# One packed table word a tile for the routed experts, instead of two or three table reads an engine

### What is the reference?

```python
probs = softmax(x @ gate_w)
topv, topi = jax.lax.top_k(probs, K)
for e in range(E):
    h = silu(x @ w1[e]) * (x @ w3[e])
    out = out + comb[:, e:e + 1] * (h @ w2[e])    # comb: topv at topi, 0 elsewhere
t = t + out + shared_or_base_expert(x)
```

### What does the change do?

`place` appends seven DVE operations that build, for each tile, one 32-bit word: bits 0 to 4 the ordinal, bit 5 whether the tile is new, bit 6 whether the next one is, from bit 7 the ordinal of the tile before. `step` on PE, ACT and DVE reads this word alone and takes it apart with register operations. SyncE's loop and the reads outside `step` stay as they were.

```diff
+        def expert_of(eng, l, i):
+            packed = table(eng, word, i, 128 * EXP[l]["e"] - 1)
+            return packed & 31, (packed >> 5) & 1, (packed >> 6) & 1, packed >> 7
...
# PE, step
-                        last_o, next_o = table(pe, ordi, i - 1, x["e"] - 1), table(pe, ordi, i + 1, x["e"] - 1)
+                        o, _, after, last_o = expert_of(pe, l, i)
+                        next_o = o + after
...
# ACT, step (DVE's step likewise)
-                        o, new = table(act, ordi, i, x["e"] - 1), table(act, newi, i, 1)
-                        after = table(act, newi, i + 1, 1)
+                        o, new, after, _ = expert_of(act, l, i)
...
# DVE, place, part 2
                     own(v.tensor_copy(newi[:, 0:n + 1], newf[:, 0:n + 1]))
+                    own(v.memset(ixw[:, 0:1], 0))
+                    own(v.tensor_scalar(ixw[:, 1:n], ordi[:, 0:n - 1], 1, None, ALU.logical_shift_left))
+                    own(v.tensor_tensor(ixw[:, 0:n], ixw[:, 0:n], newi[:, 1:n + 1], ALU.bitwise_or))
+                    own(v.tensor_scalar(ixw[:, 0:n], ixw[:, 0:n], 1, None, ALU.logical_shift_left))
+                    own(v.tensor_tensor(ixw[:, 0:n], ixw[:, 0:n], newi[:, 0:n], ALU.bitwise_or))
+                    own(v.tensor_scalar(ixw[:, 0:n], ixw[:, 0:n], 5, None, ALU.logical_shift_left))
+                    own(v.tensor_tensor(word[:, 0:n], ixw[:, 0:n], ordi[:, 0:n], ALU.bitwise_or))
```

More of the change, by code:

```diff
@@ L255, in build @@
         tiles, stores, odd_last, has = (*(H[:, c:c + n].bitcast(I32) for c, n in ((3310, 1), (3312, 2), (3314, 1))), H[:, 3320:3336])
+        ixw = H[:, 3590:3590 + N_IOTA].bitcast(I32)
+        word = H[:, 3530:3530 + N_IOTA].bitcast(I32)
         slots = H[:, 3072:3072 + N_IOTA].bitcast(I32)
@@ L1755, in step @@
                     with dve.If(nt > i):
-                        o, new = table(dve, ordi, i, x["e"] - 1), table(dve, newi, i, 1)
-                        after = table(dve, newi, i + 1, 1)
+                        o, new, after, _ = expert_of(dve, l, i)
                         with dve.If(after > 0):
```

### What does the profiler show before the change?

One profiled execution on the slowest core, in us unless ns is written; L12 is line 12 of the kernel. 1 busy time (PEld: TensorE's weight loads), 2 busy tenths in 40 slices (PEclk: granted clock), 3 DMA queues, 4 the chain that ended last, 5 costly groups with the idle time before them and its releaser, 6 DMA issues.

```text
span 1936.1 us, 32495 instructions
## 1 busy us (share of the span) xinstructions
PE 1718.2 (89%) x9980; PEld 1432.5 (74%) x9981; DVE 996.1 (51%) x1841; ACT 752.5 (39%) x1587; POOL 349.5 (18%) x418
## 2 busy tenths in 40 slices
PE   8999799889989999999478884999899998999982
PEld 3898677668768888888366763888688787898871
DVE  2233666654644436455466565344553635455665
ACT  1230355633333324334235554444333224344451
POOL 0030200000301213132221105000000432334430
PEclk9999899999999999999689996999999999999995
DMA  6000000120054324454400021000500025355666
GB/s 242 0 0 0 1 1 2 66 76 1 1 196 153 129 110 152 162 208 161 174 1 1 1 110 65 1 0 1 222 1 1 1 55 171 135 177 178 209 205 228
DMA packets 75416, 174.14 MB, mean 90 GB/s; under 512 B 16288, under 2 KB 22592, under 8 KB 69696
## 3 DMA queue, kind: packets, MB, share of 16 engines
q1 hardware_dynamic: 64064, 141.45, 20.6%
q0 software_dynamic: 11264, 31.53, 4.8%
HBM read 150.87 MB, written 22.08 MB: 89 GB/s over the span
## 4 chain that ended last, share of the span: by engine, by line
PE 76%; DVE 12%; ACT 4%; DMA 3%; issue 3%; POOL 1%; DVEq 0%; SPq 0%; POOLq 0%; ACTq 0%
PE PS L609 25%; PE PS L952 17%; PE PS L972 9%; PE PS L914 9%; PE PS L667 6%; PE PS L613 5%; PE PS L736 2%; ACT SC L1085 2%; DVE mx L1433 2%; DVE R L1373 2%; PE PS L768 1%; DMA WC<-in_e_gu 1%; PE PS L621 1%; DVE SC L1524 1%; DVE WE L1719 1%
## 5 line engine op out<-in xcount | busy, mean ns | idle before, releaser
L952 PE MATMUL PS<-WE,XE 128*128 128x512 f32 (+1 forms) x1944 | 398.4, 362 | 8.4 <-DVE WE L1719 7.3
L952 PEld LDWEIGHTS PS<-WE,XE 128*128 128x128 f32 x1944 | 340.8, 190 | 49.9 <-issue 8.5
L609 PE MATMUL PS<-XH,GU 128*128 128x512 f32 x864 | 280.9, 394 | 12.8 <-DVE XL L1531 9.6
L613 PE MATMUL PS<-CST,SC 128*128 128x128 f32 (+2 forms) x1149 | 178.2, 293 | 90.1 <-DVE SC L1408 27.4
L613 PEld LDWEIGHTS PS<-CST,SC 128*128 128x128 f32 (+2 forms) x1149 | 143.0, 150 | 127.5 <-issue 40.4
L972 PE MATMUL PS<-WE,XE 128*128 128x512 f32 (+1 forms) x855 | 215.0, 403 | 12.6 <-DVE WE L1719 7.0
L1719 DVE TENSOR_TENSOR WE<-WC,WE 128x704 fp32r<-128x704 f32 (+2 forms) x144 | 191.7, 1371 | 64.6 <-ACT WE L1207 43.0
L914 PE MATMUL PS<-DN,HID 128*128 128x512 f32 x840 | 202.3, 390 | 3.4 <-DVE HID L1703 3.2
L609 PEld LDWEIGHTS PS<-XH,GU 128*128 128x128 f32 x864 | 164.5, 190 | 48.9 <-DVE XL L1531 9.9
L972 PEld LDWEIGHTS PS<-WE,XE 128*128 128x128 f32 (+1 forms) x855 | 158.4, 191 | 46.5 <-DVE WE L1719 7.7
L914 PEld LDWEIGHTS PS<-DN,HID 128*128 128x128 f32 x840 | 157.3, 188 | 37.4 <-DVE HID L1703 5.0
(11 more groups left out here) (219 smaller groups left out, 2320.0 us busy)
## 6 DMA issues: line engine op xcount, KB each, us to landing
WC<-in_e_gu SPq DMA_DIRECT2D x16, 2048.0 KB, 8.4
WC<-in_e_gu SPq DMA_DIRECT2D x32, 704.0 KB, 4.3
WC<-in_e_d SPq DMA_DIRECT2D x16, 1024.0 KB, 7.3
WC<-in_e_d SPq DMA_DIRECT2D x16, 512.0 KB, 4.1
WAB<-ytok SPq DMA_DIRECT2D x8, 1024.0 KB, 12.5
WAB<-in_s_w SPq DMA_DIRECT2D x1, 5632.0 KB, 16.2
WAB<-in_base_gu SPq DMA_DIRECT2D x4, 1024.0 KB, 6.0
xrows<-SC SPq DMA_DIRECT2D x16, 256.0 KB, 2.5
```

The source lines that it names most:

```text
L609: last = nc.tensor.matmul(out, lhsT, rhs, start=n == 0, stop=n == len(pairs) - 1)
L613: return nc.tensor.transpose(out, src, ident if ident_ is None else ident_)
L952: last = nc.tensor.matmul(PS[:, 2 * blk + part, 0:bw], lhsT, rhs, start=k == 0 and m == 0, stop=k == KC - 1 and m == 2)
```

### How long did it take before?

| | before |
|---|---|
| Time, median of 3 runs | 1932.68 us (1931.63 to 1936.42) |
| The profiled execution, its time | 1937.91 us |
| The profiled execution, its span | 1936.1 us |
| PE busy (matmul) | 1718.2 us, 89% of the span |
| DVE busy | 996.1 us, 51% |
| ACT busy | 752.5 us, 39% |
| PE's share of the chain that ended last | 76% |
| Layer 2's experts (600 to 905 us): idle time ahead of PE's matmuls of lines 952, 972 and 613 | 0.0 us each |
| Layer 2's `place`, end: PE's wait for DVE's line 1667 at 513.91 us | 0.21 us |
| Tiles in layer 3's expert stage (936 matmuls of line 952, 24 a tile) | 39 |

### What did the forecast say?

PE was taken to bound the expert stages, so the gain was capped by its idle time: 1932.7 us, less 3.5 for reads in layer 3, plus 2.7 for the placements, gives about 1932 us, range 1926 to 1937.

### Faster or slower?

Change in run time: -0.23%.

| | before | after |
|---|---|---|
| Time, median (range) | 1934.32 us (1931.63 to 1937.07), 8 runs | 1929.26 us (1927.51 to 1931.05), 8 runs |
| Ratio to before, 95% interval | 1 | 0.9977 (0.9967 to 0.9986) |
| The profiled execution, its span | 1936.1 us | 1927.4 us |
| VectorE instructions | 1841 | 1855 |

The change makes the kernel faster by 0.23%, some 5 us. The two profiled spans differ by 8.7 us, but 3.1 us of that lies ahead of anything the change touches: one of TensorE's (PE's) waits in layer 2's dense expert, before the placement, comes at 494.38 us before and at 491.32 us after. So the two traces are compared stretch by stretch here, not by their spans. Lines have moved: 952 is now 960, 972 is 980, 613 is 621, 1667 is 1682, 1719 is 1734, 1740 (the hidden product) is 1755, and the table read, 347, is 349.

A forecast was written before the change was run, and what follows sets the result against it.

The forecast's parts named there:

- PE bounds the stages and the reads mostly run ahead: Expert stages: PE is the bound, table reads are sequencer work mostly ahead of it; layer 2's stage has nothing to gain.
- The price of a read, 0.6 to 0.65 us: One table read: about 0.30 us of load plus two register operations near 0.15 us each.
- The placement's cost, 2.7 us: Layers 2 and 3: seven chained operations per placement, about 1.4 us each on PE's path, add 2.7 us in all.
- The gain in layer 3, 3.5 us: Layer 3's expert stage: fewer reads take 1.5 us off issue and 2 us off DVE's waits.
- the 18.3 us of such waits: Layer 3's PE idle time possibly from late reads: 3.4 us issue, 9.4 us low weights, 5.5 us hidden product.
- DVE's waits as the larger share: Layer 3: 2 us of the 3.5 us gain comes off DVE's waits, 1.5 us off issue.
- The slower way, 1938 us: Saved reads stay hidden and the longer placement, gathers out of step, costs 2.7 us twice over; chance of slower 0.08.
- The faster way, 1926 us: Layer 3: late reads make nearly all 18.3 us of waits, half comes back; chance 0.13 of over 0.3% faster.
- the class within 0.3%: Whole kernel: the time stays within 0.3% of before; chance 0.79.

### Why was the prediction partly right?

**What the time turned on.** The main cause of the faster time is that VectorE (DVE) reads less from the tables in layer 3's expert stage. In five of its steps DVE splits the down weights of one expert and then the gate and up weights of the next; its three table reads, 2.1 us in a row, stood between the two splits and put the hidden product, which follows on DVE, off until TensorE (PE) had run dry. With DVE alone reading the word these five steps became 0.93 to 0.97 us shorter, 4.8 us in all, and the kernel took 0.9987 of the time before. With the word built and read by nobody it took 1.0027, and with ACT and PE but not DVE reading the word 1.0016. So DVE's reads are worth about 7.6 us, ACT's and PE's about 2 us, and building the word costs about 5, which leaves the 4 to 5 us measured. Every ratio is known to about 0.1%, so each of these prices is uncertain by 2 to 3 us, and that of ACT's and PE's reads is not clear of noise. What of DVE's 7.6 us goes beyond the five steps is not traced to single waits.

**PE bounds the stages and the reads mostly run ahead: right.** Layer 2's expert stage, where PE had no idle time ahead of its three groups of matmuls, gave nothing back (371.8 us before, 372.8 after). In layer 3 most of the 38 steps from one tile to the next keep their length, 6.73 us. The Trainium skill says in Perfetto Trace Analysis, section Sequencer Loop, that a sequencer pushes engine instructions into a queue and executes control instructions itself. This case agrees: in the step into tile 21 of layer 3 (counted from 0) DVE's reads began at 1746.9 us while its split of the weights ran until 1747.99.

**The price of a read, 0.6 to 0.65 us: right, a little low for DVE.** In that step DVE's three reads took 2.1 us, 0.7 us each.

**The placement's cost, 2.7 us: right for the waits, low for the whole.** PE's waits behind the two placements grew by 3.0 us. With the word built and read by nobody the kernel took 5.2 us more (3.3 to 7.0), and with the seven operations doubled 2.5 us more again. What the first set costs beyond its waits stays open.

**The gain in layer 3, 3.5 us: the step that failed.** The term was mis-sized: from the kernel with the word unread to the full change it measured 9.7 us, and the stage between ScalarE's first and last Silu became 9.15 us shorter. The prediction capped the gain by the idle time in the rows of PE's matmuls and took 1.5 us from issue (PE's own reads) and 2 us from the waits for DVE. It was DVE's share that was too small: with DVE alone changed the kernel took 7.7 us less than with the word unread, and with DVE alone left out 7.5 us more than with the full change, while ACT's and PE's reads together gave 2.1 us. PE's matmul rows understate the idle time. In the step into tile 21 the row of the matmul behind the hidden product shows 0.37 us of idle time and that of its weight load 0.81 us, with 0.38 us of issue time ahead of the next load, and the step was 0.93 us shorter after the change. Summed over the stage, the loads waited 8.7 us for the hidden product where the matmuls show 5.5. The Trainium skill says in Perfetto Trace Analysis, in its summary of the profiler's window for each engine type, that the end it reports for TensorE is an estimate. The trace fits that: in the kernel after, the nine matmuls of the down product are shown until 1746.16 us, past the start of PE's next matmul at 1745.99, and in the kernel before the same nine are shown until 1751.01 us, though their last load ended at 1750.57. The prediction also took only 3.5 us of the 18.3 us of such waits without working out the share. Each of them could have been laid beside DVE's reads in the same step.

**DVE's waits as the larger share: right in kind, open in place.** The prediction named two waits for DVE, 9.4 us for split weights and 5.5 us for the hidden product, and did not say from which its 2 us would come. The wait for the split weights hardly moved (7.7 to 7.1 us by the loads of the down product). It was the wait for the hidden product, behind the split on the same engine, that fell (8.7 to 4.1 us by the loads).

**The slower way, 1938 us: half of it came true.** It joined two things, a placement that costs twice its waits and reads that stay hidden. The first was measured (+5.2 us with the word unread, though a second set of operations added only 2.5 us). The second was not: the reads gave 9.7 us. The faster way, 1926 us, had half of 18.3 us of waits come back, 9.2 us. That is near the gain measured, and it was the dearer placement that kept the time above it.

**The verdict.** 1932 us and no measurable change were forecast; 1929.26 us and 0.23% faster, clear of noise, were measured. The time lies in the range and the class within 0.3% was the likely one, but partly by luck: the cost came out at 5 us where 2.7 were put down and the gain at near 10 where 3.5 were, and the two misses partly cancelled.

### What carries over to other kernels?

A register read between two pieces of work on an engine counts where that engine is the late one, even if its busy share is only half: here DVE was busy for 51% of the span before, and three reads on it in five steps of one stage cost 4.8 us, about half of the whole gain from the reads. To bound what PE can win, take the idle time from its weight loads, or the distance between equal events of another engine, and not from its matmuls' rows: here the loads waited 8.7 us for the hidden product where the matmuls showed 5.5 us. If values used for branching are packed, pack them first for the engine that holds the others up, and look for a place to build the word that nobody waits for.

### What did the runs show that was not expected?

PE with fewer reads was slower in some steps. With PE reading the word and DVE still reading its three tables, the gate product followed a late hidden transposition about 0.3 us later than with PE's two reads (its loads' issue time was 6.0 us in 10 waits with PE alone changed and 6.6 us in 11 with PE and ACT changed, 3.2 us in 9 before). The register operations that take the word apart are the likely reason; it was not tested. With all three engines reading the word this does not show (1.0 us in 2), as the hidden product is then hardly ever late.

A wait can carry the wrong name. In the step into tile 21 of the kernel before, DVE's 1.20 us ahead of the next low weights were put down to ACT, whose piece had been done some 1.3 us earlier. With ACT and PE reading the word and DVE its three tables, the same gap is called issue, 1.21 us long. In both kernels DVE's own reads, which do not count as busy, lie in the gap (until 1749.0 us before, where the next piece starts at 1749.20).
